# Sorted-token slots of 128 rows, three buffers for an expert's matrices and eight for the rows

**Profiler page.** The page is one execution under the profiler, slowest core; times in us unless marked ns, Lnnn a source line. Parts: engine busy times, 40 slices in busy tenths (PEclk is TensorE's granted clock), DMA queues, the critical chain, the costliest instruction groups (busy, mean ns, idle before and its releaser), DMA issues. The chain is left out here.

```text
span 5458.8 us, 38512 instructions
## 1 busy us (share of the span) xinstructions
PE 4234.4 (78%) x11737; PEld 2076.5 (38%) x11737; DVE 3774.2 (69%) x2865; ACT 2539.4 (47%) x4349; POOL 2694.2 (49%) x1278
## 2 busy tenths in 40 slices
PE   2598988888888889898989888686985111699795
PEld 1133333333333333333333334562544000378452
DVE  0299999999999999999999735003314899422263
ACT  0476667676767676666667524112021222211242
POOL 4288788887888888888887700110000333111000
PEclk9899999999999999999999979787575555799896
DMA  2223232322323132313232200330010000135100
GB/s 52 85 83 131 87 117 98 115 109 94 115 98 136 69 135 77 138 71 133 83 131 81 96 9 1 97 96 17 0 53 9 0 0 0 36 89 143 38 1 9
DMA packets 94857, 399.92 MB, mean 73 GB/s; under 512 B 18259, under 2 KB 42980, under 8 KB 59164
## 3 DMA queue, kind: packets, MB, share of 16 engines
q1 hardware_dynamic: 85508, 381.15, 20.0%
q0 software_dynamic: 6464, 9.68, 0.6%
q10 hardware_dynamic: 2680, 6.62, 0.5%
HBM read 378.63 MB, written 18.77 MB: 73 GB/s over the span
## 5 line engine op out<-in xcount | busy, mean ns | idle before, releaser
L832 POOL TENSOR_TENSOR H<-H,CR 128x2048 f32<-128x2048 f32 x352 | 1591.9, 4530 | 352.1 <-DVE H L892 351.8
L892 DVE TENSOR_TENSOR_SCAN H<-DA,DB 128x2048 f32<-128x2048 f32 x384 | 1696.7, 4418 | 82.1 <-PE Y L715 74.0
L715 PE MATMUL Y<-H,ident 128*128 128x512 f32 x3072 | 1455.7, 625 | 100.7 <-POOL H L832 100.7
L767 ACT ACTIVATE DA<-DT,A 128x512 f32<-128x512 f32 x1536 | 974.6, 710 | 148.3 <-DVE H L892 147.1
L715 PEld LDWEIGHTS Y<-H,ident 128*128 128x128 f32 x3072 | 608.3, 202 | 945.0 <-issue 783.6
L879 DVE TENSOR_TENSOR DB<-DTUP,BR 128x2048 f32<-128x2048 f32 x384 | 882.2, 2298 | 83.6 <-ACT DTUP L775 62.2
L419 PE MATMUL R<-FO,WIN 96*128 96x512 f32 x792 | 371.4, 605 | 37.8 <-ACT G L467 32.8
L436 PE MATMUL R<-U,DG 128*128 128x508 f32 (+3 forms) x792 | 356.7, 593 | 8.1 <-ACT U L427 8.1
L2605 PE MATMUL T<-ident_b,PR 128*128 128x128 bf16 x192 | 29.0, 307 | 355.1 <-DVE PR L2738 355.1
L1475 PE MATMUL R<-XF,WU 96*128 96x256 f32 x1080 | 241.5, 383 | 3.2 <-ACT XF L1539 1.8
L419 PEld LDWEIGHTS R<-FO,WIN 96*128 96x128 f32 x792 | 149.6, 192 | 244.0 <-issue 176.7
(11 more groups left out here) (495 smaller groups left out, 6403.5 us busy)
## 6 DMA issues: line engine op xcount, KB each, us to landing
BR<-bc_rows SPq DMA_DIRECT2D x130, 1024.0 KB, 7.0
CR<-bc_rows SPq DMA_DIRECT2D x130, 1024.0 KB, 5.9
WU<-s_up SPq DMA_DIRECT2D x17, 1152.0 KB, 9.2
DG<-m_diag SPq DMA_DIRECT2D x17, 768.0 KB, 4.3
WIN<-m_in SPq DMA_DIRECT2D x17, 576.8 KB, 4.8
WD<-s_down SPq DMA_DIRECT2D x17, 576.0 KB, 4.0
WD<-a_w SPq DMA_DIRECT2D x15, 579.0 KB, 3.8
WU<-a_w SPq DMA_DIRECT2D x15, 576.0 KB, 5.5
```

The source lines that it names most:

```text
L715: ins = nc.tensor.matmul(Y[:, :], c["ident"][:, :], H[:, v % RING, r, :], start=(n == 0), stop=(n == STATE - 1))
L767: nc.scalar.activation(DA[:, v % RING, r, :], DT[:, m, half[j % 2]], ACT.Exp, scale=A[:, t % 2, at:at + 1]).then_inc(s["da_ready"], 1)
L832: nc.gpsimd.tensor_tensor(H[:, v % RING, :, :], H[:, v % RING, :, :], CR[:, q, :, :], ALU.mult).then_inc(s["hc_done"], 1)
L892: nc.vector.tensor_tensor_scan(H[:, v % RING, :, :].rearrange("p r t -> p (r t)"), DA[:, v % RING, :, :].rearrange("p r t -> p (r t)"), DB ...
```

**Old kernel.**

- time, median of three: 5445.69 us
- profiled execution: time, span: 5460.56 us, 5458.8 us
- TensorE matmul busy: 4234.4 us (78%)
- up matmuls, L1475, 96x256 f32, x1080: 241.5 us busy, 3.2 us idle before
- loads `WU<-s_up`, 1152 KB, to landing: 9.2 us
- loads `WU<-a_w`, 576 KB, to landing: 5.5 us
- loads `WD<-s_down`, 576 KB, to landing: 4.0 us
- loads `WD<-a_w`, 579 KB, to landing: 3.8 us

**Task.**

```python
# gelu stage, 8 experts, hidden width 768
logits = xn @ gate_w
top_logits, top_idx = jax.lax.top_k(logits, 2)
top_gates = jax.nn.softmax(top_logits, axis=-1)
h = jax.nn.gelu(jnp.einsum('td,edh->teh', xn, w1) + b1, approximate=False)
y = jnp.einsum('teh,ehd->ted', h, w2) + b2
out = jnp.einsum('ted,te->td', y, gates)
# SwiGLU stage, 8 routed and 2 shared experts, hidden width 768
h = jax.nn.silu(g) * u
...
out = shared_all.sum(axis=1) / 2 + jnp.einsum('teh,te->th', routed_all, combine)
```

**Patch.** A slot holds 128 rows instead of 256, so 23 slots are always computed instead of 15 (2944 rows instead of 3840). `WU`, `WD` and `B2` get three buffers instead of two, the rows eight buffers of 128 rows instead of five of 256. SyncE's order becomes: `WU` and `WD` of slot j (`B2` too in the gelu stage), then the rows of slot j+1. The results in `YS` go round four buffers of 128 rows as before, numbered by half slot before and by slot now; each semaphore for rows belongs to one buffer.

```diff
-SLOT = 256
+SLOT = 128
+PARTS = SLOT // P
 N_SLOTS = (2 * TOK + 8 * (SLOT - 1)) // SLOT
...
-    E, NR, NX, WIDTH = 8, 4, 5, HT_TILES * DIM + (0 if gated else HT_TILES)
+    E, NR, NW, NX, WIDTH = 8, 4, 3, 4 + 4 // PARTS, HT_TILES * DIM + (0 if gated else HT_TILES)
...
-        WU = sb("WU", [KP, 2, KC, mats * HID])
-        WD = sb("WD", [P, 2, WIDTH])
-        B2 = sb("B2", [1, 2, DIM])
+        WU = sb("WU", [KP, NW, KC, mats * HID])
+        WD = sb("WD", [P, NW, WIDTH])
+        B2 = sb("B2", [1, NW, DIM])
...
-        XG = sb("XG", [P, NX, 2, ROW])
+        XG = sb("XG", [P, NX, PARTS, ROW])
...
+        def pairs_until(n):
+            return len(tiles) * (n + 1) if n < shared else dense_pairs + pairs * (n - shared + 1)
+
+        def downs_until(n):
+            return TT * (n + 1) if n < shared else dense_downs + PARTS * (n - shared + 1)
...
+            def load_rows(j):
+                if j >= NX:
+                    sp.wait_ge(s["ys_ready"], PARTS * (j - NX + 1) + 4)
+                sp.dma_start(XG[:, j % NX, :, :], rows[j * SLOT:(j + 1) * SLOT, :].rearrange("(h p) w -> p h w", p=P)
+                             ).then_inc(s[f"x_in{j % NX}"], 16)
...
-                if j < 2 and shared:
-                    sp.wait_ge(s["pair_in"], len(tiles) * (j + 1))
-                elif j >= 2:
-                    sp.wait_ge(s["pair_in"], dense_pairs + pairs * (j - 1))
-                sp.dma_start(WU[:, n % 2, :, :].rearrange("p k m -> p (k m)"),
+                if n >= NW:
+                    sp.wait_ge(s["pair_in"], pairs_until(n - NW))
+                sp.dma_start(WU[:, n % NW, :, :].rearrange("p k m -> p (k m)"),
                              w_up[bass.ds(e, 1), :, :].rearrange("a p n -> p (a n)")
-                             ).then_inc(s[f"up_in{n % 2}"], 16)
+                             ).then_inc(s[f"up_in{n % NW}"], 16)
+                if n >= NW:
+                    sp.wait_ge(s["down_out"], downs_until(n - NW))
+                sp.dma_start(WD[:, n % NW, :], w_down[bass.ds(e, 1), :, :].rearrange("a p n -> p (a n)")
+                             ).then_inc(s[f"down_in{n % NW}"], 16)
+                if not gated:
+                    sp.dma_start(B2[:, j % NW, :], b2[bass.ds(e, 1), :]).then_inc(s[f"b2_in{j % NW}"], 16)
                 if j == 0:
                     sp.wait_ge(own["scattered"], 16 * 2 * TT)
-                if j >= NX:
-                    sp.wait_ge(s["ys_ready"], 2 * (j - NX + 3))
-                sp.dma_start(XG[:, j % NX, :, :], rows[j * SLOT:(j + 1) * SLOT, :].rearrange("(h p) w -> p h w", p=P)
-                             ).then_inc(s[f"x_in{j % 3}"], 16)
...
+                    load_rows(0)
+                if j + 1 < N_SLOTS:
+                    load_rows(j + 1)
...
-                for h in range(2):
-                    if j > 0:
-                        pe.wait_ge(s["ys_ready"], 2 * (j - 1) + h + 1)
+                for h in range(PARTS):
+                    at_ = PARTS * j + h
+                    if at_ >= 2:
+                        pe.wait_ge(s["ys_ready"], at_ - 1)
```

More of the change, by code:

```diff
@@ L1271, in sparse_experts @@
         before, all_ones = sb("before", [P, P], BF16), sb("all_ones", [P, P], BF16)
-        limit, over = sb("limit", [P, E, 4]), sb("over", [P, E, 4])
+        limit, over = sb("limit", [P, E, TOK // SLOT]), sb("over", [P, E, TOK // SLOT])
         blocks, upto, base, unit = (sb(n, [P, E]) for n in ("blocks", "upto", "base", "unit"))
@@ L1277, in sparse_experts @@
         XR = [sb(f"XR{i}", [P, TT, ROW]) for i in range(2)]
-        WU = sb("WU", [KP, 2, KC, mats * HID])
-        WD = sb("WD", [P, 2, WIDTH])
-        B2 = sb("B2", [1, 2, DIM])
+        WU = sb("WU", [KP, NW, KC, mats * HID])
+        WD = sb("WD", [P, NW, WIDTH])
+        B2 = sb("B2", [1, NW, DIM])
         counts = sb("counts", [P, TT * E], I32)
-        XG = sb("XG", [P, NX, 2, ROW])
+        XG = sb("XG", [P, NX, PARTS, ROW])
         XF = sb("XF", [KP, 2, KC, SLOT])
         H = sb("H", [P, 2, HT_TILES, SLOT])
-        YS = sb("YS", [P, 2, 2, DIM])
+        YS = sb("YS", [P, 4, DIM])
         HS = sb("HS", [P, HT_TILES, TOK]) if shared else None
@@ L1302, in sparse_experts @@
             nc, "made numbered counted zero_acc step logits_in turned row_copied rows_ready exp_in exp_done selected ranked "
-            "placed slots_known tails up_in0 up_in1 down_in0 down_in1 b2_in0 b2_in1 x_in0 x_in1 x_in2 x_turned x_ready pair_in act_done "
-            "hidden_done down_out added ys_ready results_in joined"))
+            "placed slots_known tails up_in0 up_in1 up_in2 down_in0 down_in1 down_in2 b2_in0 b2_in1 b2_in2 x_turned x_ready pair_in act_done "
+            "hidden_done down_out added ys_ready results_in joined " + " ".join(f"x_in{i}" for i in range(NX))))
         block = ctx.enter_context(nc.Block())
@@ L1319, in _ @@
             pool.wait_ge(s["counted"], 1)
-            pool.iota(counts[:, 0:4 * E], pattern=[[0, E], [SLOT, 4]], base=0, channel_multiplier=0
+            pool.iota(counts[:, 0:E * (TOK // SLOT)], pattern=[[0, E], [SLOT, TOK // SLOT]], base=0, channel_multiplier=0
                       ).then_inc(s["numbered"], 1)
             pool.wait_ge(s["numbered"], 2)
-            pool.tensor_copy(limit[:, :, :].rearrange("p e b -> p (e b)"), counts[:, 0:4 * E]).then_inc(s["counted"], 1)
+            pool.tensor_copy(limit[:, :, :].rearrange("p e b -> p (e b)"),
+                             counts[:, 0:E * (TOK // SLOT)]).then_inc(s["counted"], 1)
             pool.wait_ge(s["counted"], 3)
@@ L1347, in _ @@
             for j in range(N_SLOTS):
-                for h in range(2):
-                    pool.wait_ge(s["ys_ready"], 2 * j + h + 1)
+                for h in range(PARTS):
+                    at_ = PARTS * j + h
+                    pool.wait_ge(s["ys_ready"], at_ + 1)
                     nc.gpsimd.indirect_dma_start(
                         results, bass.IndirectOffsetOnAxis(ap=XG[:, j % NX, h, DIM + 1:].bitcast(I32), axis=0),
-                        YS[:, j % 2, h, :], None).then_inc(own[f"stored{j % 2 * 2 + h}"], 16)
+                        YS[:, at_ % 4, :], None).then_inc(own[f"stored{at_ % 4}"], 16)
+        def pairs_until(n):
+            return len(tiles) * (n + 1) if n < shared else dense_pairs + pairs * (n - shared + 1)
+        def downs_until(n):
+            return TT * (n + 1) if n < shared else dense_downs + PARTS * (n - shared + 1)
         @block.sync
         def _(sp):
+            def load_rows(j):
[3 more added lines that the diff above has]
+                             ).then_inc(s[f"x_in{j % NX}"], 16)
             for n in range(shared):
-                sp.dma_start(WU[:, n % 2, :, :].rearrange("p k m -> p (k m)"), w_up[E + n]).then_inc(s[f"up_in{n % 2}"], 16)
-                sp.dma_start(WD[:, n % 2, :], w_down[E + n]).then_inc(s[f"down_in{n % 2}"], 16)
+                sp.dma_start(WU[:, n, :, :].rearrange("p k m -> p (k m)"), w_up[E + n]).then_inc(s[f"up_in{n}"], 16)
+                sp.dma_start(WD[:, n, :], w_down[E + n]).then_inc(s[f"down_in{n}"], 16)
             sp.wait_ge(s["slots_known"], 1)
@@ L1384, in _ @@
+                if j + 1 < N_SLOTS:
+                    load_rows(j + 1)
             for i in range(4):
-                sp.wait_ge(own[f"stored{i}"], 16 * ((N_SLOTS - i // 2 + 1) // 2))
+                sp.wait_ge(own[f"stored{i}"], 16 * ((PARTS * N_SLOTS - i + 3) // 4))
             for i in range(2):
@@ L1396, in dense_up @@
                     if i == 0:
-                        pe.wait_ge(s[f"up_in{n % 2}"], 16 * (n // 2 + 1))
+                        pe.wait_ge(s[f"up_in{n % NW}"], 16 * (n // NW + 1))
                     if at_ >= 2:
@@ L1401, in dense_up @@
                         for k in range(KC):
-                            ins = nc.tensor.matmul(R[(2 * at_ + a) % NR][:, :], WU[:, n % 2, k, a * HID + m * P:
+                            ins = nc.tensor.matmul(R[(2 * at_ + a) % NR][:, :], WU[:, n % NW, k, a * HID + m * P:
                                                    a * HID + (m + 1) * P], XN[:, k, cols],
@@ L1407, in dense_down @@
             def dense_down(n):
-                pe.wait_ge(s[f"down_in{n % 2}"], 16 * (n // 2 + 1))
+                pe.wait_ge(s[f"down_in{n % NW}"], 16 * (n // NW + 1))
                 for t in range(TT):
@@ L1415, in dense_down @@
                     for m in range(HT_TILES):
-                        ins = nc.tensor.matmul(D[t % 2][:, 0:DIM], HS[:, m, t * P:(t + 1) * P], wd[:, n % 2, m, :],
+                        ins = nc.tensor.matmul(D[t % 2][:, 0:DIM], HS[:, m, t * P:(t + 1) * P], wd[:, n % NW, m, :],
                                                start=(m == 0), stop=(m == HT_TILES - 1))
@@ L1452, in turn @@
             def turn(j):
-                pe.wait_ge(s[f"x_in{j % 3}"], 16 * (j // 3 + 1))
+                pe.wait_ge(s[f"x_in{j % NX}"], 16 * (j // NX + 1))
                 if j > 0:
@@ L1475, in up @@
```

(36 more changed lines are left out.)

**After the run.** Change in run time: -3.0%.

The kernel takes 5285.6 us, the median of four runs (5273.51 to 5290.4), against 5446.89 us before, also of four: a ratio of 0.9696 over the runs with a 95% interval of 0.9674 to 0.9719 (the two medians alone give 0.9704). The profiled execution took 5290.4 us, with a span of 5288.7 us.

What follows compares the result with a forecast made beforehand. It took SwiGLU to be bound by a never-idle TensorE, gelu slots to be held by late rows and a 0.84 clock. Savings of 35 us (SwiGLU) and 95 us (gelu), both on the path, led to 5318 us, range 5285 to 5385.

Steps and rivals of the forecast that it cites:

- 95 in the gelu stage: Gelu expert slots: about 238 us before, 143 us after at 6.2 us a slot, waits for rows mostly vanishing; 95 us saved.
- the up matmuls halve: Up in both expert stages: 128 columns instead of 256 with weight loads hidden, 0.22 us a matmul halving to 0.11.
- The strongest counter-case: Weight loads show in full, SwiGLU slots 11.4 us (43 us lost); crowded loads hold gelu slots at 10.4 us: 5488 us.
- the SwiGLU term: SwiGLU expert stage: TensorE never idle, 15 slots 219 us before; 23 slots at 8.0 us, 184 us after; 35 us saved.
- The allowance for crowded transfers: SwiGLU slot: loads 7.2 us at 254 GB/s, hardly less than TensorE's 7.6 us; 8.0 us taken.
- the end of the gelu waits: Gelu slots: matrices a slot earlier and rows ahead of the next matrix mostly end the waits; 6.2 us a slot.

**Why the prediction was too cautious.**

The forecast was 5318 us, with a range of 5285 to 5385: 35 us saved in the SwiGLU stage and 95 in the gelu stage (130 together, which gives 5316). The kernel took 5285.6 us, at the lower edge of the range.

**The cause of the gain.** The change gains 161 us by the medians (5446.89 to 5285.6), from two sources. The larger is the rows: 23 slots of 128 rows are 2944 computed rows in each stage instead of 3840. With everything as in the change but 30 slots, thus 3840 rows again, the kernel took 5388.93 us, 103 us more; the traces put the seven slots at 94.7 us. The other is the order: a slot's rows are now loaded ahead of the matrices of the slot that uses them. In the old order TensorE stood still at the turn (the transposing of a slot's rows), 2.94 us in the gelu slot looked at, and worked at the lower clock afterwards. With the new order alone the kernel took 5374.8 us against 5450.09, 75 us less; in the gelu stage 30 us of that were waits and 31 the same matmuls at a higher clock. The gain in rows needs the third buffer: slots of 128 rows with two buffers took 5381.15 us, no less than slots of 256 with two. Computed for equally many rows the small slot is dearer, not cheaper: 5388.93 us against 5365.27 for slots of 256 rows with the same order and buffers. It loads each expert's matrices twice as often, and in the SwiGLU stage the DMA share rose from 0.43 to 0.94. Step by step from 5450.09 us by the medians: the order saves 75 us, the third buffer about 10 (not clear of noise), the halved slot costs 24, and the rows no longer computed save 103.

**Right: the up matmuls halve.** These multiply a slot's rows by its first matrix, `WU`. The forecast took a weight load to hide behind 128 columns, from router matmuls with 8 columns at 0.22 us each at half the clock. The 48 up matmuls of a SwiGLU slot went from 10.53 to 5.52 us. The strongest counter-case, weight loads that show at 0.19 us each and a slot of 11.4 us, did not occur: a slot takes 7.53 us. The Trainium skill, page "TensorE: Matmul & The Clock Gate", section "LDWEIGHTS (loading the stationary operand)", has the load's time go by the weights' columns; by its formula an estimate of 107 ns for 128. The trace agrees with that as an upper bound: each record of up has weights of its own, and they come (5.52 - 0.275) / 47 = 112 ns apart. Whether the load or the 128 columns sets these 112 ns is not shown, for half of what 256 columns took (10.53 / 48 = 0.22 us) is the same.

**Right in size: the gelu stage.** The forecast saw that the rows stood behind other loads in SyncE's queue and that the granted clock was only 0.84, and took 95 us. Its time before, 238 us, was that of all the slots and not 15 x 16.9 = 254. The stretch went from 278.0 to 179.5 us, 98.5 less. A steady slot costs 5.56 us and not the 6.2 taken, for the waits went entirely; the first slots, still at 1.2 GHz, took some of that back (the first two ups take 5.46 us each, later ones 2.84). By the traces the order alone gives 61.0 of the 98.5 us and the rows no longer computed 34.3.

**Wrong: the SwiGLU term, 35 us forecast, 56.4 measured.** The step that failed is the sentence that TensorE is never idle there, with a slot at 14.6 us. That came from one slot without a wait at its turn. Other turns before the change waited 1.05, 1.62 and 1.09 us for rows, 9.7 us over the stage; the 15 slots took 233.6 us from the first up (4839.7) to the end of the last scaling by the gate (5073.3), not 15 x 14.6 = 219. With the new order alone no turn of this stage waited for rows, and the stage took 11.9 us less. After the change the same stretch is 4727.25 to 4904.6, 177.4 us, where 23 x 8.0 = 184 had been taken: 7.53 us a slot up to the eighteenth. So 14.6 of the missing 21 us lie in the time before and 6.6 in the time after. The allowance for crowded transfers was not wrong in kind. The forecast had the transfers at 7.2 us a slot, below TensorE's 7.6; where they ran without a break, late in the stage with 30 slots (a full DMA share, 1.02), a slot took 8.1 to 8.5 us, and in the change itself TensorE waited 0.65, 0.59 and 0.47 us for `WU` in three of the last four slots. The 23 slots end before this costs much.

**Missing: 12 us outside the changed stages.** In the traces the stretch after the gelu stage, down to linear attention, fell from 126.3 to 114.3 us with the same instructions. Of these 12.0 us, 10.7 lie in the projections of linear attention (63.6 us before, 52.9 after), where the granted clock stayed high for longer. No term of the forecast was for it. It is read from single executions, and what share of it belongs to the medians stays open.

**The third buffer was given the wrong share.** The forecast put the end of the gelu waits down to matrices a slot earlier and rows ahead of the next matrix, together. At 256 rows the order alone does nearly all (5374.8 us) and the third buffer adds nothing measurable (5365.27, with intervals of the ratios that overlap). At 128 rows it decides: without it the time is 5381.15, with it 5285.6. The Trainium skill, page "Perfetto Trace Analysis", section "Optimization Strategy", says that the same gap repeating on the engine that should be saturated can mean too little room for the next tile, in buffer count or tile size. Here the trace agrees for the small slots (a wait of 1.51 and 1.55 us for `WU` in two successive SwiGLU slots with two buffers), but for the large ones the repeated gap was a matter of order in the queue.

**What to carry to other kernels.**

Before adding buffers, look at what stands ahead of the late load in its queue: a small load that is needed first belongs ahead of the big one that is needed later. Smaller tiles that cut padding paid here only when the loads could run as far ahead in time as before, so change tile size and number of buffers together, and price them for equal work as well, to see what is padding saved and what is overhead. Ask too how many tiles the head start of the loads will last: here it ended after 16 to 18 slots. And take a stage's time before from its whole stretch, not from one period: one slot without a wait hid 15 us here.

**What the hardware showed unexpectedly.**

After the gelu stage the granted clock differed between the kernels, though the instructions are the same. Windows of the kernel before, in the projections of linear attention (behind the range stand its length and PE busy; PEclk is the third figure from the end):

```profile
3766.00:3775.00 9.00, 9.00 (x23) 4.05 (x22) 2.54 (x4) 0.49 (x1) 0.00 (x0) 0.94 0.00 0
3775.00:3785.00 10.00, 10.00 (x15) 3.54 (x14) 0.56 (x1) 0.49 (x1) 0.00 (x0) 0.50 0.00 0
```

and of the kernel after, the same projections:

```profile
3666.00:3675.00 9.00, 9.00 (x24) 3.80 (x24) 2.40 (x4) 0.49 (x1) 0.00 (x0) 1.00 0.00 0
3675.00:3692.00 17.00, 12.38 (x32) 4.99 (x32) 5.09 (x5) 2.76 (x4) 3.41 (x2) 0.91 0.00 0
```

Before, the clock fell to 1.2 GHz about 38 us into these projections although TensorE showed no idle time; after, it stayed at 2.4 GHz to their end, and the same matmuls took 10.7 us less. The three traces with three buffers, the change among them, have the stretch from the last scatter to the clipping at 114 to 116 us, the three with two at 122 to 126. In all six, the sooner the clock rose in these projections, the sooner it fell again: where the first eight matmuls took 5.49 us it fell after 38 us, at 6.63 and 6.68 after 44, at 6.84 after 51, and at 7.05 and 7.10 not before their end. Why the clock fell while TensorE was busy, no run here shows.
